# An attention and mixture-of-experts kernel: scatters placed between selections, first stacks made by TensorE, two value buffers

**Profile.** How to read it: one execution, slowest core, us unless ns; L and a number is a source line. 1 busy time by engine, 2 the same in 40 slices (tenths; PEclk the granted TensorE clock), 3 DMA queues, 4 the chain that set the end, 5 groups by cost and what they waited for, 6 DMA issues and landing times.

```text
span 375.6 us, 7038 instructions
## 1 busy us (share of the span) xinstructions
PE 285.2 (76%) x1977; PEld 156.9 (42%) x1977; DVE 240.4 (64%) x952; ACT 193.6 (52%) x429; POOL 156.6 (42%) x232
## 2 busy tenths in 40 slices
PE   5439889999787926877972987973868989999910
PEld 4102333223244301233320343421857978999810
DVE  3439657579787952379994566350689756667607
ACT  1300636458675532266651466560436857888814
POOL 7500252123623365143348034346037754665630
PEclk9555555569998895599885599595898999999975
DMA  5261052222540230161111000601434777665135
GB/s 141 98 190 33 19 170 46 71 72 74 187 123 2 72 106 22 44 197 45 43 50 52 1 3 1 169 20 38 118 103 117 193 193 211 200 198 156 47 125 226
DMA packets 36997, 37.31 MB, mean 99 GB/s; under 512 B 6452, under 2 KB 29398, under 8 KB 36960
## 3 DMA queue, kind: packets, MB, share of 16 engines
q1 hardware_dynamic: 34688, 32.65, 29.7%
q0 software_dynamic: 2272, 4.22, 3.4%
HBM read 24.64 MB, written 12.54 MB: 99 GB/s over the span
## 4 chain that ended last, share of the span: by engine, by line
PE 54%; issue 12%; DVE 11%; POOL 10%; DMA 6%; ACT 5%; SPq 1%; POOLq 0%; ACTq 0%; DVEq 0%
PE banks L590 12%; PE banks L676 8%; PE banks L553 7%; POOL x_rows L1220 6%; PE banks L687 6%; PE banks L576 5%; PE banks L618 4%; PE banks L600 3%; DVE scratch L909 2%; POOL p_t L1256 2%; PE banks L611 2%; PE banks L623 2%; PE banks L648 1%; DMA x_rows<-zeros 1%; DVE qk_rest L917 1%
## 5 line engine op out<-in xcount | busy, mean ns | idle before, releaser
L909 DVE CUSTOM_DVE_ANT_0 scratch<-banks,causal 128x128 bf16<-128x128 f32 (+3 forms) x256 | 113.9, 486 | 44.0 <-PE banks L553 42.7
L751 ACT ACTIVATE p_t<-banks 128x512 f32<-128x512 f32 (+1 forms) x192 | 93.9, 529 | 61.6 <-PE banks L576 61.0
L553 PE MATMUL banks<-k_stack,q_stack 48*128 48x256 bf16 (+3 forms) x256 | 72.4, 371 | 15.0 <-DMA k_stack<-k_planes 9.1
L590 PE MATMUL banks<-p_t,v_ones 128*32 128x128 f32 (+3 forms) x512 | 62.1, 569 | 27.6 <-POOL p_t L1256 25.1
L1256 POOL TENSOR_SCALAR_AFFINE_SELECT p_t<-p_t 128x512 f32<-128x512 f32 x64 | 39.3, 636 | 86.7 <-ACT p_t L751 86.7
L576 PE MATMUL banks<-q_stack,k_stack 50*128 50x128 bf16 (+3 forms) x256 | 70.6, 360 | 0.4 <-ACT p_t L751 0.3
L553 PEld LDWEIGHTS banks<-k_stack,q_stack 48*128 48x128 bf16 x256 | 18.3, 101 | 79.7 <-DVE row_max L909 44.0
L676 PE MATMUL banks<-xt_s,w_s 128*128 128x128 f32 x312 | 44.1, 286 | 6.9 <-ACT xt_s L781 6.8
L1112 DVE TENSOR_TENSOR h_s<-banks,b_s 128x512 f32<-128x512 f32 x39 | 27.0, 692 | 32.2 <-PE banks L676 29.3
L676 PEld LDWEIGHTS banks<-xt_s,w_s 128*128 128x128 f32 x312 | 39.6, 199 | 8.9 <-ACT xt_s L781 8.8
L687 PE MATMUL banks<-w_s,a_s 128*128 x312 | 41.9, 278 | 0.9 <-ACT y_s L802 0.7
(11 more groups left out here) (151 smaller groups left out, 321.7 us busy)
## 6 DMA issues: line engine op xcount, KB each, us to landing
w_s<-W SPq DMA_DIRECT2D x47, 256.0 KB, 3.0
q_stack<-q_planes SPq DMA_DIRECT2D x32, 96.0 KB, 2.2
k_stack<-k_planes SPq DMA_DIRECT2D x32, 96.0 KB, 2.4
x_s<-x_rows SPq DMA_DIRECT2D x39, 64.5 KB, 2.5
p_t<-y_rows SPq DMA_DIRECT2D x4, 512.0 KB, 4.8
q_planes<-parts SPq DMA_DIRECT2D x4, 384.0 KB, 2.5
k_planes<-parts SPq DMA_DIRECT2D x4, 384.0 KB, 2.5
q_planes<-parts SPq DMA_DIRECT2D x4, 256.0 KB, 2.9
```

The lines of the kernel that those rows point to most:

```text
L553: last = nc.tensor.matmul(ps_scores[:, unit % RING, 2 * P * at:2 * P * at + width], q_stack[rows, n % GROUPS, place(r), t * P:(t + 1) * P] ...
L590: last = nc.tensor.matmul(ps_pv[32 * r:32 * r + 32, j * P:SEQ], v_ones[:, j, R * (n % GROUPS) + r], p_t[:, n % 2, at:at + PT_WIDTH[j]], st ...
L751: nc.scalar.activation(p_t[:, n % 2, at:at + size], ps_shifted[:, unit % RING, 0:size], ACT.Exp, scale=SCALE).then_inc(exp_done, 1)
L909: nc.vector.tensor_tensor_reduce(out=scratch[:, count % 4, 0:width], in0=ps_scores[:, unit % RING, 2 * P * at:2 * P * at + width], in1=cau ...
```

**Timings so far.**

| | us |
|---|---|
| median of 3 runs | 375.93 |
| the profiled execution | 377.32 |
| its span in the trace | 375.6 |
| PE busy | 285.2 |
| DVE busy | 240.4 |
| ACT busy | 193.6 |
| POOL busy | 156.6 |

**Reference program.**

```python
def attn(x, qw, kw, vw, ow):              # x is the layer norm of the input
    Q, K, V = (split_heads(x @ w, 16) for w in (qw, kw, vw))
    score = einsum('bhqd,bhkd->bhqk', Q, K) / sqrt(128) - 1e10 * (1 - causal)
    return merge_heads(einsum('bhqk,bhkd->bhqd', softmax(score), V)) @ ow

def ffn(x, W1, b1, W2, b2, Wg, bg):       # x is the layer norm of the sum
    topk_scores, topk_idx = top_k(einsum('bsd,de->bse', x, Wg) + bg, 2)
    comb = (one_hot(idx_flat, 8) * softmax(topk_scores)[..., None]).sum(axis=1)
    h = einsum('td,edf->etf', tokens, W1) + b1[:, None, :]
    a = where(even_expert, gelu(h), silu(h))
    y = einsum('etf,efd->etd', a, W2) + b2[:, None, :]
    return einsum('te,etd->td', comb, y)

x = x + attn(layernorm(x), qw, kw, vw, ow)
x = x + ffn(layernorm(x), W1, b1, W2, b2, Wg, bg)
```

**Patch.** The eight scatters of batches 0 and 1 move from one slot of the seventh step behind into eight slots of the next step; those of batch 2 move behind all attention events, into the start of the tail. The stages in the shared bank stand two slots apart, and the value projection is 19 slots earlier, into one of two buffers. The stacks of step 0 are no longer loaded through DRAM: twelve matmuls with 0/1 matrices pick their rows from the parts, and VectorE and ScalarE copy them out of PSUM. GpSimd makes the 0/1 matrices; the ones in the key stacks are written by ScalarE. TensorE does 34 idle transposes at the start where it did 18, then 8 and 4 behind two stages of batch 0, and two behind each scores unit of the second half of step 0 and all of step 1. The rows' weights are computed before the scatter and travel with the rows, so that ScalarE applies them as it saves a block's output, and the last sums are plain additions.

```diff
-WARM_UP = 18
+WARM_UP = 34
+WARM_ON = 8
...
-FIRST_AHEAD = 3
+FIRST_AHEAD = 2
...
     for slot in range(NSC):
-        if slot == 3 and valid(n + 1):
+        if slot == 2 and valid(n + 1):
             events.append(("max_split", n + 1, None))
-        if slot == 4 and valid(n + 1):
+        if slot == 5 and valid(n + 1):
             events.append(("max_transpose", n + 1, None))
         if valid(n + 2):
             events.append(("scores", n + 2, slot))
...
             events.append(("shifted", n, slot))
         if valid(n - 1) and slot in PV_SLOT:
             events.append(("pv", n - 1, PV_SLOT[slot]))
-        if slot == 4 and valid(n - 2):
+        if slot == 1 and valid(n - 2):
             events.append(("out_transpose", n - 2, None))
         for name, offset, at, *parts in PER_BATCH:
             if slot == at:
                 per_batch(name, offset, *parts)
+                if name == "k_project" and batch_at(n, offset) == 0:
+                    events.extend(("first_stack", 0, i) for i in range(R // 2))
     return events
 
 
...
     (2, 1): [("project", B3, None)] + [("ln2_stats", B3, i) for i in range(TILES + 1)],
     (3, 0): [("ln2_normalise", B3, i) for i in range(TILES)],
-    (3, 1): [("share", B3 - 1, i) for i in range(3)] + [("bias", B3 - 1, i) for i in range(2)],
-    (4, 0): [("choose", B3, i) for i in range(13)] + [("masks", B3, None)],
-    (4, 1): [("place", B3, i) for i in range(5)],
+    (3, 1): [("bias", B3 - 1, i) for i in range(2)],
+    (4, 0): [("choose", B3, i) for i in range(13)] + [("masks", B3, None), ("weigh", B3, 0), ("weigh", B3, 1)],
+    (4, 1): [("share", B3, i) for i in range(3)] + [("weigh", B3, 2)] + [("place", B3, i) for i in range(5)],
     (5, 0): [("table", B3, i) for i in range(2)],
     (5, 1): [("table", B3, i) for i in range(2, 5)],
     (6, 0): [("table", B3, i) for i in range(5, 7)],
@@ -195,14 +200,15 @@
     (7, 1): [("table", B3, i) for i in range(10, 11)],
     (8, 0): [("table", B3, i) for i in range(11, 12)],
     (8, 1): [("table", B3, i) for i in range(12, 14)],
-    (13, 0): [("share", B3, i) for i in range(3)],
     (14, 0): [("bias", B3, i) for i in range(2)],
     (15, 1): [("bias_project", B3 - 1, None)],
     (19, 1): [("bias_project", B3, None)],
 }
 POOL_TAIL = {
+    -1: [("spread", B3 - 1, i) for i in range(CHOICES * TILES)],
     3: [("ln2_power", B3, None), ("x2_transpose", B3, None)],
-    5: [("gap_power", B3, None)] + [("spread", B3, i) for i in range(CHOICES * TILES)],
+    4: [("gap_power", B3, None)],
+    5: [("spread", B3, i) for i in range(CHOICES * TILES)],
 }
 MAIN = [e for n in range(FIRST_STEP, STEPS) for e in plan(n)]
...
+        pick = sb("pick", [P, 2, 3, R, HALF], BF16)
+        ones_rows = sb("ones_rows", [P, 1])
...
+        half_of = sb("half_of", [P, EXPERTS])
+        half_f = sb("half_f", [P, CHOICES, TILES])
...
+        ps_first = banks[:, RING:RING + 4]
...
+        x_weights = x2n[:, :, :, P + 1]
...
-                if n == 0:
+                if n == 1:
                     sp.wait_ge(ones_ready, 1)
                 if n >= GROUPS:
                     sp.wait_ge(shifted_ready, NSH * (n - GROUPS + 1))
                 for stack, planes, written in ((q_stack, q_planes, q_written), (k_stack, k_planes, k_written)):
-                    if g == 0:
+                    if g == 0 or n == 1:
                         sp.wait_ge(written, 16 * 3 * (b + 1))
                     for h in range(2):
                         sp.dma_start(stack[HALF * h:HALF * h + SCORE_ROWS, g],
...
-                    if b == 0:
-                        load_stacks(0)
...
-                    if i == 0:
-                        pe.wait_ge(stack_loaded[n % 2], 16 * 4 * (n // 2 + 1))
+                    if n and i == 0:
+                        pe.wait_ge(stack_loaded[n % 2], 16 * 4 * ((n + 1) // 2))
+                    if not n:
+                        pe.wait_ge(first_ready[0], place(r) + 1)
...
-                elif stage in ("q_project", "k_project"):
+                elif stage == "q_project":
                     shared(stage, n)
                     if n == 0:
                         pe.wait_ge(w_loaded, 16 * 7)
-                    w = qw_s if stage == "q_project" else kw_s
-                    nc.tensor.matmul(ps_shared, w[:, :], xn_t[:, n % 2], start=True, stop=True)\
+                    nc.tensor.matmul(ps_shared, qw_s[:, :], xn_t[:, n % 2], start=True, stop=True)\
                         .then_inc(shared_filled, 1)
+                elif stage == "k_project":
+                    if n:
+                        shared(stage, n)
+                    nc.tensor.matmul(ps_shared if n else ps_scores[:, 0], kw_s[:, :], xn_t[:, n % 2],
+                                     start=True, stop=True).then_inc(shared_filled, 1)
+                elif stage == "first_stack":
+                    if i == 0:
+                        pe.wait_ge(pick_ready, 1)
+                        for part in range(2):
+                            pe.wait_ge(part_ready[part], 2)
+                            for at in range(R):
+                                picked(at, part)
+                        pe.wait_ge(part_ready[2], 2)
+                    for side in range(2):
+                        picked(2 * i + side, 2).then_inc(first_filled, 1)
...
+            def picked(at, part):
+
+                side = at % 2
+                return nc.tensor.matmul(ps_first[:, at], pick[:, side, part, at - side:at - side + 2].rearrange("p r i -> p (r i)"),
+                                        parts[:, side, part], start=(part == 0), stop=(part == 2), skip_group_check=True)
+
...
-            def warm(times):
+            def warm(times, bank):
 
                 for _ in range(times):
-                    nc.tensor.transpose(ps_scores[:, 0, 0:P], ident[:, :], ident[:, :])
+                    nc.tensor.transpose(bank[:, 0:P], ident[:, :], ident[:, :])
 
             pe.wait_ge(ident_ready, 1)
-            warm(WARM_UP)
+            warm(WARM_UP, ps_scores[:, RING - 1])
             for event in MAIN:
                 attention(*event)
+                stage, n, i = event
+                if stage in ("x_transpose", "k_project") and n == 0:
+                    warm(WARM_ON if stage == "x_transpose" else WARM_ON // 2, ps_scores[:, RING - 1])
+                if stage == "scores" and (n == 0 and i >= NSC // 2 or n == 1):
+                    warm(2, ps_pv)
...
+            act.wait_ge(ident_ready, 1)
+            nc.scalar.activation(k_stack[:, 1:].rearrange("p g i (c t) -> p (g i c) t", t=P),
+                                 ident[:, :].unsqueeze(1).to_broadcast([P, (GROUPS - 1) * (R // 2) * TILES, P]),
+                                 ACT.Copy, bias=1.0, scale=0.0).then_inc(ones_ready, 1)
+
...
+                elif stage == "first_stack":
+                    act.wait_ge(first_filled, 2 * i + 2)
+                    nc.scalar.activation(k_stack[:, 0, i], ps_first[:, 2 * i + 1], ACT.Identity, bias=ones_rows[:, 0:1])\
+                        .then_inc(first_ready[1], 1)
...
-                    act.wait_ge(v_cleared, 2)
-                    from_shared(stage, n, v_ones[:, :, :, 0:HD].rearrange("p t h i -> p t i h"),
+                    act.wait_ge(v_cleared, 4)
+                    if n >= 2:
+                        act.wait_ge(pv_done, GROUPS * (n - 1))
+                    from_shared(stage, n, v_ones[:, n % 2, :, :, 0:HD].rearrange("p t h i -> p t i h"),
                                 ps_shared.rearrange("p (t i h) -> p t i h", t=TILES, i=HD))
...
-                act.wait_ge(table_ready, 1 + [s < end for _, end in PHASES].index(True))
-                nc.scalar.activation(y_s[:, s % WRITES], ps_y[:, s % 2, 0:P], ACT.Copy, scale=scale_s[:, s:s + 1])\
+                nc.scalar.activation(y_s[:, s % WRITES], ps_y[:, s % 2, 0:P], ACT.Copy,
+                                     scale=x_s[:, s % X_RING, P + 1:P + 2])\
...
-            for b in range(BATCHES):
-                act.wait_ge(y_loaded[b], 16)
-                for t in range(TILES):
-                    last = nc.scalar.activation(y_f[:, b, t, P:], y_f[:, b, t, P:], ACT.Copy, scale=shares[:, b, 1, t:t + 1])
-                last.then_inc(weighed, 1)
-
...
+                elif stage == "first_stack":
+                    dve.wait_ge(first_filled, 2 * i + 1)
+                    nc.vector.tensor_copy(q_stack[:, 0, i], ps_first[:, 2 * i]).then_inc(first_ready[0], 1)
...
+                elif stage == "weigh":
+
+                    written()
+                    if i == 0:
+                        if n == 0:
+                            dve.wait_ge(consts_ready, 1)
+                        nc.vector.tensor_tensor(where[:, 0], first, per_tile(half_of), ALU.mult)
+                        mark(nc.vector.tensor_tensor(where[:, 1], second, per_tile(half_of), ALU.mult))
+                    elif i == 1:
+                        mark(nc.vector.tensor_reduce(half_f[:, :, :], where, AX_X, ALU.add))
```

(103 more changed lines are left out.)

2 lines of the change are left out of this document (1 added, 1 removed), and 2 rows, old and new, of the table PER_BATCH.

**Estimate beforehand.** Before the tail each engine was taken to keep the others waiting in turn; savings of 23 (scatters) + 3 (clock) + 5 (prelude) + 4 (small changes) + 1 (end) + 2 (idle transposes) = 38 us gave 338 us, range 324 to 352.

**Effect.** Faster: a run takes 9.2% less time than it did.

The changed kernel takes 347.58 us (median of 4 runs, 339.71 to 354.3) against 375.56 us. The forecast was 338 us, 324 to 352. The runs lie around 342 us, at a mean granted clock of TensorE of 0.84 to 0.86, or around 353 us, at about 0.81, and every ratio to the kernel before that is given here is that of the faster kind of run: 0.9085, with a 95% interval of 0.9005 to 0.9165. The profiled execution took 354.3 us (span 352.6), at a mean clock of 0.807.

The account below looks back on a forecast made before the run.

Parts of the forecast that it names:

- Scatters: Three scatter bursts, each about 10 us of the chain; moving them costs 3, 3 and 1 us: 30 - 7 = 23 us saved.
- 3 us of clock: Behind the scatter bursts: a clock that falls less there gives another 3 us.
- 4 us for the first two over three batches: In the batches: the earlier value projection and wider spacing give about 4 us over three batches.
- Idle transposes behind scores: The gamble: an early clock rise returns 5 us or more; otherwise 36 more transposes cost about as much; 2 us gained counted.
- Prelude: Before first scores: picks and copy, some 1.5 us, replace 6.7; key projection skips a 0.70 us wait; 6 less 1 for warm-up.
- The end: At the end: scaled additions, 1.14 us for a batch, become plain ones, 1 us gained.
- the small changes of each batch: The earlier value projection and wider spacing, about 4 us over three batches.

**Why the total fell within the range and two of its terms were wrong.**

The main cause of the gain is the place of the scatters. With the eight scatters of each of batches 0, 1 and 2 put back in one row in the changed kernel, it took 12.7 us more by the median and 16.2 us more from the lowest time to the lowest. Moved alone, in the kernel before, they took 18 us off 377.83 by the median and 27 from lowest to lowest; the whole change took off 25.6 and 34 on that chip. The wait that goes is seen directly: TensorE waited 31.3 us for GpSimd before (25.1 in the value products, three waits of up to 9.0 us, and 6.2 in the transpose of the maxima), 6.0 us after, 7.7 with the scatters moved alone, and 24.4 with the bursts put back.

**Scatters, forecast 23 us and 3 us of clock.** The mechanism and the size were right where they can be read. GpSimd takes its work in order, a scatter holds it for 0.96 us and the next starts 1.26 us after it, so that eight in a row took 10.1 us and TensorE waited up to 9.0 us behind them. The forecast had a gain of 7 us for each of the first two bursts and 9 for the third. The first two lie between the attention transposes (a stage that every kernel has once for each batch) of batches 0 and 2. That stretch took 118.9 us before and 101.8 and 101.9 in the two executions of the changed kernel, and 115.2 with the bursts put back: 13.4 us, 6.7 for each. The remaining 3.7 of the 17.1 us belong to the wider spacing of the stages in the shared bank, the second value buffer and the clock together; no run separates them, and the forecast had 4 us for the first two over three batches. The third burst lies between batches 2 and 3. That stretch took 42.3 us before, 28.3 or 40.8 after, according to the clock, and 38.0 with the burst put back. So for the third burst there is only the wait, 8.4 us with the burst put back.

The Trainium skill, page "GPSIMD Engine Reference", section "When to use GPSIMD", says that a DMA issued by GpSimd has its descriptors generated by cores of that engine. The trace agrees in that each scatter is 0.96 us or more of busy GpSimd. In the kernel before, selections whose exponentials were done by 135.8 us, after the second of eight scatters, started only at 143.28 us, behind the last.

**Idle transposes behind scores, forecast 2 us gained, measured 9 to 10 us lost.** This is the step that failed. The forecast put against each other a rise of the clock, worth 5 us or more, and a cost of about as much, and counted 2 us gained. With them alone taken out, the runs at the like mean clock went from 341.8 and 343.5 us to 331.7 to 334.2 us. The cost was priced too low: a pair takes 0.62 us at 1.2 GHz, and 18 pairs are 11 us. The rise did not come where it was wanted: the granted clock was 0.50 from 22 to 40 us both without them and in the execution of 340.0 us with them; in the other execution with them it was 0.78 between 30 and 36 us and 0.50 again behind it. Without them TensorE was already busy for 16.4 of the 18 us from 22 to 40 us, so that each pair went nearly whole onto the path. The input transposes of batch 1 came at 37.1 or 38.6 us with them and at 31.3 without. They spent almost the whole head start of the prelude: it was 9.0 us at the first scores, and at the transposes of batch 1, which came at 37.7 us before, it was 0.6 us or gone.

**Prelude, forecast 5 us, measured 9.0 us at the first scores.** The first scores start at 15.8 us and not at 24.8. The subtraction behind the key projection ends 4.3 us earlier, at 12.7 us and not at 17.0, and from there to the first scores it takes 3.1 us and not 7.8. With the first stacks loaded through DRAM again, and without the idle transposes behind scores, that last part took 8.4 us, so the picks (the matmuls that make these stacks) are worth 5.3 us; the forecast had 5.2 (6.7 less 1.5). The term that was mis-sized is the rest, for which the forecast had 0.7 us for the key projection in a bank of its own, less 1 us for the longer warm-up. TensorE had waited 1.4 us between the two projections, and now it doesn't; at the high clock the projections take 1.13 and 0.87 us, where they took 2.09 each; and the first of them starts 0.7 us earlier. The longer warm-up was no cost: with the short one the first scores came 0.8 to 1.5 us later, and the time was 1.5 us longer by the medians, on another chip and not clear of the noise.

**The end, forecast 1 us.** 19.5 us from the last expert matmul to the end of the span became 17.6, so 1.9.

**The sum.** For scatters, clock and the small changes of each batch the forecast had 30 us. Between the attention transposes of batches 0 and 3, where the three bursts lie, the time fell from 161.2 us by 31.1 in the 340.0 us execution and by 18.5 in the other. For prelude and idle transposes it had 5 and 2 us; they were 9 gained and 9 to 10 lost, and at batch 0's attention transposes the changed kernel was 3.0 or 4.4 us ahead. At the end 1 us was forecast and 1.9 measured. That the total fell within the range, 34 us below 375.93 at its lower times and 23 at its upper ones, owes something to errors that cancelled: the prelude gave 4 us more than forecast and the idle transposes 11 to 12 us less, and the stretch of the third burst became 14.0 us shorter in the one execution and 1.5 in the other.

**What the forecast had not seen: two kinds of execution, 12 us apart by the clock.** The same changed kernel runs in 340 or in 352.6 us of span. Up to the attention transposes of batch 2 the two traces agree within 1.4 us. Then, in the stage that takes 40.8 us in one, TensorE is busy for 36.00 of 36.00 us at 0.50; the other has the same stage behind it in 28.3 us at 0.94. The kernel before is at 0.50 from 9 to 80 us, and the mean clock of its runs was 0.76 to 0.87 with times of 372 to 383 us that don't follow it closely (377.15 us at 0.860, 377.83 at 0.774); why the clock tells less there was not tested.

The Trainium skill, page "TensorE: Matmul & The Clock Gate", section "Part 1: The HAM clock gate", has two clocks, 1.2 GHz for an idle engine and 2.4 GHz for a busy one. The drop in the prelude agrees: with the short warm-up the engine was busy for 0.47 of 2 us, and the clock was 0.50 from 10 to 12 us. The stretch at 204 to 240 us of the changed kernel does not: the engine was busy for 36.00 of 36.00 us and stayed at 0.50. There the measurement decides: the busy time of the profile alone doesn't tell the clock.

What stays open: why the clock falls at about 203 us in some executions and not in others, what the third burst costs apart from the clock, which of the wider spacing and the two value buffers gives the remaining microseconds, and what computing the rows' weights ahead of the scatter does besides the end; none of these was run alone.

**What to carry to other kernels.**

Where an engine takes its work in order, put long jobs that nobody waits for (here scatters of 1.26 us each) in small groups between the short ones that others wait for, or behind the last of them. Look for the single long wait (9 us here) and not at the engine's busy share, which was 42%. Filler work to hold a clock has to fit into time in which the engine would be idle: in steps where TensorE was busy for 91% of the time at the low clock it cost 9 to 10 us, and ahead of the first scores it cost nothing that could be measured. Once the waits are gone, compare several executions with their granted clock before judging a change of a few microseconds.

**What the runs showed of the hardware that was not expected.**

TensorE stayed at a granted clock of 0.50 while busy for 36.00 of 36.00 us (204 to 240 us, changed kernel), and in another execution of the same program did that stage at 0.94. In the prelude, with 34 idle transposes of 128x128 float32 until about 8 us, and 8 and 4 more behind two stages, the clock stayed at 1.00 up to 16 us; with 18 of them and a gap it was 0.50 at 10 to 12 us. With the same kind of transpose, two behind each scores unit from 20 us on, the clock stayed at 0.50 from 20 to 50 us in one execution; in another it was 0.78 between 30 and 36 us and 0.50 again behind it.
